# Both long attentions of a two-layer kernel: each front as one chunked stage, head 0's rows copied inside SBUF, the first maxima turned earlier

## The chip, the core and the metric

The kernel runs on one core of one Trainium2 chip. Times are device microseconds of that core. The kernel before took 1786.27 us (median of 3 runs, 1783.18 to 1790.97).

## The reference

The input is one sequence of 2048 tokens by 128 channels. Two layers follow. Each computes `x + s * silu(f)`, where `s` is a dense attention and `f` a second branch, both on a layer norm of `x`. What bears on the change is the front of each long attention:

```python
xn = _layernorm(x)
# layer 0 (_L0_attn_ref)
zn = (xn - mean) / sqrt(var + EPS) * ln_scale + ln_bias
q, k, v = zn @ w_qkv          # 16 heads of 8 channels
out = softmax(q k^T / sqrt(8)) v ; s = xn + out @ w_proj + b_proj
# f of layer 0: two layers of local attention (windows of 64) and gated feed-forward
x = x + s * silu(f)
xn = _layernorm(x)
# layer 1 (_L1_attn_ref): the same heads with a causal bias; f is a mixture of 8 experts, 2 taken
x = x + s * silu(f)
```

All 2048 tokens attend to all (layer 0) or to all earlier ones (layer 1).

## The kernel before, in words

The program is a row of stages. `stage` (line 42) gives each its own buffers and semaphores, and ends with a clearing of the semaphores and a barrier of all engines. Inside a stage every engine (SP for DMAs, GpSimd = POOL, TensorE, ScalarE = ACT, VectorE = DVE) has its own list of instructions in program order and waits on semaphores.

Tokens are cut into 16 tiles of 128 (`NT`), four tiles make a chunk of 512 (`CH`, `NC` = 4 chunks).

**Layer 0's front** is four steps. `load` (from line 1713) brings x and nine small tensors in and waits for all. `normalise` (L485) takes the layer norm over the input: DVE's statistics (L454, L457), POOL's root (L478, L481), DVE's scaling (L462). `project` (L499) does the second norm in the same way, turns the tokens (L537), widens them to channels by tokens with scale and bias on ACT (L561, L563), and multiplies by the weights of Q (four chunks) and then K (L545) and V (L551). Q and K are each split into three bf16 parts, one chunk at a time: first part on ACT (L568), the rest on DVE (L589), second part on ACT (L572), third on DVE (L594). SP stores the six parts, 512 KB each, into DRAM (L525), and waits for them. Then the attention stage begins with SP's loads of head rows from DRAM (`load_rows`, L201 and L203): for a head, three loads into QS and three into KS; each fills 24 partitions (3 groups of 8 rows, the head's 8 channels), 96 KB. Head 0's six loads come first, then a row of ones (L213), then head 1's six.

**Layer 1's front** begins with `gate_residual` (Silu on ACT, L1353, a product and a sum on DVE, L1360 and L1362), then `project` on x itself, without bias, and the same stores and loads.

**The attention stage** (from L124) works on steps: step g is head g // 4, query chunk g % 4. For each step it needs the maximum over the keys of each query. Max tiles (L314) write scores into three PSUM slots and DVE takes their maxima (L426, folded in L432); POOL splits the negated maximum in three bf16 numbers (L245 to L252); TensorE turns them (`transpose_max`, L330), ACT copies them out (L392, `m_rows`), and SP writes them with three small DMAs into three extra rows of QS (`load_max`, L209). Then units of 128 keys by 512 queries: product (L342), exponential on ACT (L401), product with V (L368), each four units. The max tiles run ahead of the units in an order that `max_plan` writes out by hand: a list for each unit, of tiles and turns. A turn comes a set number of items (tiles and units) behind the last tile of its step:

```python
            if k == len(mtiles) or mtiles[k][0] != mtiles[k - 1][0]:
                turns.append((mtiles[k - 1][0], items + TURN_LAG))
            if turns and items >= turns[0][1]:
                now.append(-1 - turns.pop(0)[0])
```

With `TURN_LAG` = 16, unit 0's list in layer 0 is tiles 0 to 31 and then the turn of step 0 (which has tiles 0 to 15), and the turn of step 1 stands at unit 8, 8 units ahead of its use. In layer 1 (causal, so that the first steps are short) it is tiles 0 to 19 and then the turn of step 0 (tiles 0 to 3). Step 1 begins there with unit 4, and its turn stands just ahead of that unit. `load_max` of all steps, `load_rows` of later heads and the loads of later stages' tables share SP's list, in the order of the steps. At the start of the stage POOL clears three areas (L271, L272, L274), and TensorE's first tile waits for that too.

## Time and profile before

| what | us |
|---|---|
| median of three runs | 1786.27 |
| the profiled execution | 1788.63 |
| its span | 1786.8 |
| layer 0: first x load issued; load stage over | 0.80; 10.2 |
| layer 0: first norm over; project's stage starts | 20.06; 20.8 |
| layer 0: attention stage starts; first max tile | 48.90; 59.40 |
| layer 0: first exponential's product | 81.87 |
| layer 1: gate stage starts; project's stage starts | 1199.37; 1207.41 |
| layer 1: attention stage starts; first max tile | 1234.44; 1244.84 |
| layer 1: first exponential's product | 1258.49 |

The span is cut in busy time of each engine: PE is TensorE's products, PEld its weight loads, SPq the DMA issues of SP. A row of the timeline gives start, length, engine, line, output and inputs, the number of merged instructions, and in brackets how long the engine was idle ahead of it and what ended that. A row of waits adds up such idle times: total, number, longest. PEclk and the granted clock are shares of TensorE's full clock.

### The profile page before, as it was taken

To read this page: it belongs to the slowest core of one execution; us is meant where nothing else is said; L and a number is where in the kernel's file an instruction comes from. 1 tells how busy PE (TensorE), PEld (TensorE's weight loads), DVE (VectorE), ACT (ScalarE), POOL (GpSimd) and SP (SyncE) were. 2 spreads that over 40 slices of the span, in tenths; PEclk is the share of its full clock that TensorE was granted. 3 is DMA by queue.
4 is the path that set the end of the run, shared out by engine and by line. 5 is a ranking of instruction groups with operands and counts; after the bars stand their busy time and mean duration, and the time that the engine had idled before them with its cause. 6 is when DMAs were issued, how large, how long until landed. Compare 5 with 4: busy or idle time off the path is not lost. (4 is left out here: it accounts for less than half of the span.)

```text
span 1786.8 us, 57692 instructions
## 1 busy us (share of the span) xinstructions
PE 1595.0 (89%) x23272; PEld 1010.1 (57%) x23272; DVE 1396.4 (78%) x2796; ACT 1253.8 (70%) x2835; POOL 851.6 (48%) x1326
## 2 busy tenths in 40 slices
PE   3599999999999999968996699674899999999888
PEld 2166566666666666556774477542455555555452
DVE  6589999999999999548874688545788888888444
ACT  3178888888888888738992599632578778778731
POOL 2024444444444444447862578311366766766710
PEclk9599999999999999989998999896799999999988
DMA  2100220000000000001110011102010000000000
GB/s 81 50 17 22 75 66 29 19 16 18 20 20 19 16 16 2 2 1 28 41 38 4 7 35 42 26 0 95 20 38 28 26 30 27 20 30 17 3 1 24
DMA packets 32638, 47.66 MB, mean 27 GB/s; under 512 B 13168, under 2 KB 20834, under 8 KB 32372
## 3 DMA queue, kind: packets, MB, share of 16 engines
q1 hardware_dynamic: 32372, 43.97, 8.0%
q8 instruction: 185, 3.03, 0.7%
q14 instruction: 81, 0.66, 0.1%
HBM read 27.04 MB, written 7.34 MB: 19 GB/s over the span
## 5 line engine op out<-in xcount | busy, mean ns | idle before, releaser
L426 DVE TENSOR_REDUCE mix_part_max<-mix_ps_max 128x1 f32<-128x512 f32 (+3 forms) x1664 | 985.4, 653 | 136.2 <-PE mix_ps_max L314 94.4
L401 ACT ACTIVATE mix_probs<-mix_ps_exp 128x512 f32<-128x512 f32 (+3 forms) x1664 | 829.8, 578 | 172.2 <-PE mix_ps_exp L342 125.5
L314 PE MATMUL mix_ps_max<-mix_KS,mix_QS 72*32 72x512 bf16 (+2 forms) x6656 | 713.2, 380 | 34.3 <-DMA mix_KS<-k_parts 31.1
L342 PE MATMUL mix_ps_exp<-mix_QS,mix_KS 75*32 75x512 bf16 (+3 forms) x6656 | 708.9, 373 | 17.3 <-DMA mix_QS<-mix_m_rows 16.5
L368 PE MATMUL mix_ps_out<-mix_probs,mix_v_head 128*32 128x512 f32 (+4 forms) x3584 | 446.1, 544 | 1.2 <-ACT mix_probs L401 0.9
L314 PEld LDWEIGHTS mix_ps_max<-mix_KS,mix_QS 72*32 72x32 bf16 x6656 | 265.5, 97 | 258.5 <-DVE mix_part_max L426 114.8
L342 PEld LDWEIGHTS mix_ps_exp<-mix_QS,mix_KS 75*32 75x32 bf16 x6656 | 290.4, 99 | 163.9 <-issue 85.0
L245 POOL CAST mix_m_cols<-mix_neg_max 128x4 bf16<-128x4 f32 x128 | 23.8, 186 | 506.6 <-DVE mix_neg_max L432 504.4
L368 PEld LDWEIGHTS mix_ps_out<-mix_probs,mix_v_head 128*32 128x32 f32 x3584 | 173.6, 112 | 25.2 <-issue 3.7
L264 POOL TENSOR_TENSOR mix_halves<-mix_outs,mix_lower 64x512 f32<-64x512 f32 x128 | 163.3, 1276 | 10.2
L268 POOL TENSOR_TENSOR heads_out<-mix_halves,mix_lower 32x512 f32<-32x512 f32 x128 | 163.1, 1274 | 10.2
L1026 ACT ACTIVATE local_probs<-local_ps_s,local_neg_max,local_inv_norm_q 128x128 f32<-128x128 f32 x256 | 113.3, 478 | 4.2 <-DVE local_neg_max L1097 4.2
L262 POOL COPY mix_lower<-mix_outs 64x512 f32<-64x512 f32 x128 | 77.6, 606 | 29.3 <-ACT mix_outs L409 13.2
L392 ACT ACTIVATE mix_m_rows<-mix_ps_exp 12x128 bf16<-12x128 f32 x128 | 33.4, 261 | 82.4 <-PE mix_ps_exp L330 67.2
L409 ACT ACTIVATE mix_outs<-mix_ps_out 128x512 f32<-128x512 f32 x128 | 76.8, 600 | 12.8 <-PE mix_ps_out L368 7.9
L266 POOL COPY mix_lower<-mix_halves 32x512 f32<-32x512 f32 x128 | 76.8, 600 | 8.1
L826 POOL TENSOR_TENSOR local_inv_norm_q<-local_norms_q,local_minus_half 128x8 f32<-128x8 f32 x32 | 63.8, 1993 | 2.7
L318 PE MATMUL mix_ps_max<-hide_later_keys,identity_bf 128*32 128x128 bf16 x1024 | 63.8, 226 | 0.0
L347 PE MATMUL mix_ps_exp<-hide_earlier_queries,identity_bf 128*32 128x128 bf16 x1024 | 63.2, 222 | 0.0
L1026 ACT ACTIVATION_READ_ACCUMULATOR local_probs<-local_ps_s,local_neg_max,local_inv_norm_q 128x1 f32 x256 | 58.0, 226 | 0.0
L811 POOL TENSOR_TENSOR local_straight_q<-local_straight_q,local_turned_q 128x512 f32<-128x512 f32 x32 | 40.8, 1276 | 34.3 <-DVE local_turned_q L1070 34.3
L635 DVE RECIPROCAL gather_inv<-gather_ps 128x16 f32<-128x16 f32 x32 | 8.3, 258 | 60.8 <-PE gather_ps L617 60.1
(212 smaller groups left out, 1968.5 us busy)
## 6 DMA issues: line engine op xcount, KB each, us to landing
mix_QS<-q_parts SPq DMA_DIRECT2D x96, 96.0 KB
mix_KS<-k_parts SPq DMA_DIRECT2D x96, 96.0 KB
local_v_shift<-local_v SPq DMA_DIRECT2D x62, 128.0 KB, 2.2
mix_QS<-mix_m_rows SPq DMA_DIRECT2D x384, 1.0 KB
q_parts<-proj_parts SPq DMA_DIRECT2D x6, 512.0 KB, 2.8
k_parts<-proj_parts SPq DMA_DIRECT2D x6, 512.0 KB, 2.9
wqkv<-in_wqkv SPq DMA_DIRECT2D x2, 768.0 KB
rot_cos<-in_rotary SPq DMA_DIRECT2D x2, 512.0 KB
```

The source lines that it names most:

```text
L262: nc.gpsimd.tensor_copy(lower[0:64, :], outs[64:128, g % OUT_SLOTS, :]).then_inc(halved, 1)
L264: nc.gpsimd.tensor_tensor(halves[:, :], outs[0:64, g % OUT_SLOTS, :], lower[:, :], ALU.add).then_inc(halved, 1)
L266: nc.gpsimd.tensor_copy(lower[0:VW, :], halves[VW:2 * VW, :]).then_inc(halved, 1)
L268: nc.gpsimd.tensor_tensor(mem.heads_out[VW * c:VW * (c + 1), h * CH:(h + 1) * CH], halves[0:VW, :], lower[0:VW, :], ALU.add).then_inc(out_ ...
L314: mm = nc.tensor.matmul(out[r, 0:n], QS[0:ROWS, s, i * P + r.start:i * P + r.stop], KS[0:ROWS, s, key0:key0 + n], start=True, stop=not masked)
L318: mm = nc.tensor.matmul(out[r, n - P:n], mem.ident_bf[:, r], mem.hide_later_keys[:, :], start=False, stop=True)
L342: mm = nc.tensor.matmul(out[r, 0:n], KS[0:KROWS, s, kb * P + r.start:kb * P + r.stop], QS[0:KROWS, s, c * CH + first * P:(c + 1) * CH], st ...
L368: mm = nc.tensor.matmul(ps_out[VW * j:VW * (j + 1), q0:q1], v_head[:, h % 2, units[four[key]][1], :], probs[:, b % PROB_SLOTS, key, q0:q1] ...
L401: nc.scalar.activation(probs[:, b % PROB_SLOTS, j, first * P:CH], ps_exp[unit_at[u] % EXP_SLOTS][:, 0:(TPC - first) * P], ACT.Exp, scale=S ...
L409: nc.scalar.activation(outs[:, g % OUT_SLOTS, :], ps_out[:, :], ACT.Copy).then_inc(out_taken, 1)
L426: nc.vector.tensor_reduce(part_max[:, g % 2, j, part:part + 1], ps_max[k % MAX_SLOTS][:, 0:n], AX.X, ALU.max).then_inc(max_taken, 1)
L1026: nc.scalar.activation(probs[:, i % 2, n, :], ps_s[:, half, j, :], ACT.Exp, bias=neg_max[:, n:n + 1], scale=inv_norm_q[:, i % 3, hd:hd + 1 ...
```

## The change

Each long attention's front becomes one stage, `project` in a new form, that works chunk by chunk; its five lists are written out below. QS and KS are allocated ahead of it (`Heads`), with three semaphores that the attention stage takes over. The parts of Q and K lie in the buffer `heads_out`, which the attention fills only later.

In layer 0 the stage also loads x (in four chunks from SP, from an input laid out with the tokens of a tile by partition, so that each partition reads one run of 2 KB) and the nine small tensors (from ACT), and does both norms: the input's scaling stays on DVE (`x_scale`), the second norm's moves to ACT (`scale`, with a shift that POOL works out in two operations more for each chunk). In layer 1 it does the gate: Silu on ACT, the product on POOL (`gate`), the sum on DVE (`add_gate`), the norm's scaling on DVE. K is made ahead of Q in each chunk, K's third part goes to POOL and Q's third parts stand last on DVE.

SP copies head 0's rows straight from the parts into QS and KS: 18 copies of 8 partitions by 4 KB, in place of head 0's six loads from DRAM, nine of K (after all four chunks of the first, second and third part) and nine of Q. The ones are loaded at the start. The six stores into DRAM move to the start of the attention stage, on ACT. SP waits for them behind the first `load_max`, then loads head 1's rows; POOL's first fold waits for them as well, since it writes over the parts.

The turn of step 0 comes 5 items behind its last tile (`FIRST_TURN_LAG`): behind tile 20 in layer 0 and behind tile 8 in layer 1. All other turns stay.

```diff
+FIRST_TURN_LAG = 5
...
-                turns.append((mtiles[k - 1][0], items + TURN_LAG))
+                turns.append((mtiles[k - 1][0], items + (TURN_LAG if mtiles[k - 1][0] else FIRST_TURN_LAG)))
...
+def parts_of(mem, n):
+
+    words = PARTS * T // 2
+    return mem.heads_out[:, n * words:(n + 1) * words].bitcast(BF16).rearrange("p (g t) -> p g t", g=PARTS)
...
-            load_rows(0)
-            load_rows(1)
             for g in range(STEPS):
                 load_max(g)
                 h, c = divmod(g, NC)
+                if g == 0:
+                    sp.wait_ge(heads.parts_stored, 2 * PARTS * 16)
+                    load_rows(1)
...
+                if g == 0:
+                    pool.wait_ge(heads.parts_stored, 2 * PARTS * 16)
...
+                if k == 0:
+                    pe.wait_ge(heads.first_loaded, FIRST_LOADS * 16)
...
+            for n, dram in enumerate((mem.q_parts_dram, mem.k_parts_dram)):
+                for g in range(PARTS):
+                    act.dma_start(dram[g], parts_of(mem, n)[:, g, :]).then_inc(heads.parts_stored, 16)
...
+def project(nc, mem, name, heads, src, xn, wide, w, first=None, gates=None):
...
+        @block.sync
+        def _(sp):
+            if first:
+                for c, (dst, dram) in enumerate(first[0]):
+                    sp.dma_start(dst, dram).then_inc(x_loaded[c], 16)
+            sp.dma_start(heads.KS[ROWS:KROWS, :, :], mem.ones[0:PARTS, :].unsqueeze(1).broadcast_to(
+                [PARTS, STACKS, T])).then_inc(heads.ones_set, 16)
+            for part, ready in enumerate((first_part[1], second_part[1], third_part[1])):
+                sp.wait_ge(ready, NC)
+                for g in range(PARTS):
+                    r = (g * PARTS + part) * HD
+                    sp.dma_start(heads.KS[r:r + HD, 0, :], parts[1][0:HD, part, :]).then_inc(heads.first_loaded, 16)
+            for g, ready in enumerate((first_part[0], second_part[0], third_part[0])):
+                sp.wait_ge(ready, NC)
+                for part in range(PARTS):
+                    r = (g * PARTS + part) * HD
+                    sp.dma_start(heads.QS[r:r + HD, 0, :], parts[0][0:HD, g, :]).then_inc(heads.first_loaded, 16)
...
+            def gate(c):
+                f, s = gates
+                t = slice(c * TPC, (c + 1) * TPC)
+                pool.wait_ge(activated, c + 1)
+                nc.gpsimd.tensor_tensor(s[:, t, :], s[:, t, :], f[:, t, :], ALU.mult).then_inc(gated, 1)
+
+            def third(n, c):
+                col = slice(c * CH, (c + 1) * CH)
+                pool.wait_ge(second_part[n], c + 1)
+                nc.gpsimd.tensor_tensor(parts[n][:, 2, col], rest[n][:, col], parts[n][:, 1, col],
+                                        ALU.subtract).then_inc(third_part[n], 1)
+
+            nc.gpsimd.memset(minus_half[:], -0.5).then_inc(half_set, 1)
+            pool.wait_ge(half_set, 1)
+            for i in range(NC + 3):
+                if i < NC:
+                    if first:
+                        x_root(i)
+                    else:
+                        gate(i)
+                if 1 <= i < NC + 1:
+                    root(i - 1)
+                if i >= 3:
+                    third(1, i - 3)
 
...
+            for c in range(NC):
+                pe.wait_ge(scaled, (c + 1) * TPC)
...
+                col = slice(c * CH, (c + 1) * CH)
+                pe.wait_ge(wide_ready, c + 1)
+                nc.tensor.matmul(ps[4 + c][:, :], wk[:, :], wide[:, col], start=True, stop=True).then_inc(k_made, 1)
+                nc.tensor.matmul(ps[c][:, :], wq[:, :], wide[:, col], start=True, stop=True).then_inc(q_made, 1)
...
+            def scale(c):
+                act.wait_ge(shifted, c + 1)
+                for i in tiles(c):
+                    nc.scalar.activation(xn[:, i, :], src[:, i, :], ACT.Identity, bias=shift[:, i:i + 1],
+                                         scale=rstd[:, i:i + 1]).then_inc(scaled, 1)
...
+            if first:
+                for dst, dram in first[1]:
+                    act.dma_start(dst, dram).then_inc(others_loaded, 16)
+                act.wait_ge(others_loaded, 16 * len(first[1]))
+            else:
                 for c in range(NC):
+                    t = slice(c * TPC, (c + 1) * TPC)
+                    nc.scalar.activation(gates[0][:, t, :], gates[0][:, t, :], ACT.Silu).then_inc(activated, 1)
+            for c in range(NC):
+                if first:
+                    scale(c)
+                if c:
+                    part_one(0, c - 1)
+                widen(c)
+                if c:
+                    part_two(1, c - 1)
+                part_one(1, c)
+            part_one(0, NC - 1)
+            part_two(1, NC - 1)
+            for c in range(NC):
+                part_two(0, c)
...
+            def add_gate(c):
+                t = slice(c * TPC, (c + 1) * TPC)
+                dve.wait_ge(gated, c + 1)
+                nc.vector.tensor_tensor(src[:, t, :], src[:, t, :], gates[1][:, t, :], ALU.add).then_inc(added, 1)
+                dve.wait_ge(added, c + 1)
...
+            for i in range(NC + 3):
+                if i < NC and first:
+                    x_take(i)
+                if 1 <= i < NC + 1:
+                    if first:
+                        x_scale(i - 1)
+                    else:
+                        add_gate(i - 1)
+                    take(i - 1)
+                if 2 <= i < NC + 2 and not first:
+                    scale(i - 2)
+                if i >= 3:
+                    part_rest(1, i - 3)
+                if i > 3:
+                    part_rest(0, i - 4)
+            part_rest(0, NC - 1)
+            for c in range(NC):
+                third(0, c)
...
+                    project(nc, mem, "proj0", heads, xn, zn, wide, w,
+                            first=([(x[:, t, :], a["x"][:, t, :]) for t in chunks], others, x,
+                                   (ls[:, 0:1], ls[:, 1:2])))
...
-            gate_residual(nc, mem, "gate0", f, o, x)
...
+                project(nc, mem, "proj1", heads, x, xn, wide, w1, gates=(f, o))
```

`x_take` and `take` are the statistics, `x_root` and `root` POOL's roots, `part_one`, `part_rest`, `part_two` and `third` the three parts; each does for one chunk what the lines named above did. The products with V follow K's rests, as before.

## Rows read from the trace of the kernel before

**Rows 1.** The page, busy time, share and number of instructions.
```profile
PE 1595.0 (89%) x23272; PEld 1010.1 (57%) x23272; DVE 1396.4 (78%) x2796; ACT 1253.8 (70%) x2835; POOL 851.6 (48%) x1326
```

**Rows 2.** Waits of TensorE, whole span: us in total, times, longest.
```profile
PE mix_ps_max L314 <- DMA mix_KS<-k_parts: 31.1, 2, 15.6
...
PE mix_ps_exp L342 <- DMA mix_QS<-mix_m_rows: 16.5, 6, 3.5
```

**Rows 3.** Timeline of project's stage in layer 0.
```profile
20.82 0.87 DVE L454 BATCH_NORM_STATS2 sums<-xn 128x6 f32<-128x128 f32 x4 [0.76 <-PEq L56]
...
22.55 1.01 POOL L481 TENSOR_TENSOR rstd<-rstd,minus_half 128x4 f32<-128x4 f32 x1
...
23.60 1.11 DVE L462 TENSOR_SCALAR zn<-xn,moments,rstd 128x128 f32<-128x128 f32 x4 [0.33 <-POOL rstd L481]
...
24.77 1.12 PE L537 MATMUL proj_ps<-identity,zn 128*128 128x128 f32 x4 [24.77 <-DVE zn L462]
...
25.92 0.78 ACT L563 ACTIVATE zn_wide<-proj_ps,ls 128x512 f32<-128x512 f32 x1 [3.86 <-PE proj_ps L537]
...
35.99 0.60 ACT L568 ACTIVATE proj_parts<-proj_ps 128x512 bf16<-128x512 f32 x1 [0.26 <-PE proj_ps L545]
```

**Rows 4.** Timeline of the start of layer 0's attention.
```profile
49.98 0.15 POOL L274 MEMSET mix_v_head<- 128x32 f32 x1
...
59.40 11.00 PE L314 MATMUL mix_ps_max<-mix_KS,mix_QS 72*32 72x512 bf16 x76 [15.58 <-DMA mix_KS<-k_parts]
```

**Rows 5.** Timeline of layer 1, from the gate stage to step 1.
```profile
1199.37 1.28 ACT L1353 ACT_TABLE_LOAD   x1 [7.39 <-PEq L56]
1200.67 2.19 ACT L1353 ACTIVATE f<-f 128x512 f32<-128x512 f32 x4
...
1244.84 0.30 PE L314 MATMUL mix_ps_max<-mix_KS,mix_QS 72*32 72x128 bf16 x4 [15.48 <-DMA mix_KS<-k_parts]
...
1248.32 0.20 POOL L252 TENSOR_TENSOR mix_m_cols<-mix_m_rest,mix_m_cols 128x4 bf16<-128x4 f32 x1
...
1258.49 0.62 PE L342 MATMUL mix_ps_exp<-mix_QS,mix_KS 75*32 75x512 bf16 x4 [3.45 <-DMA mix_QS<-mix_m_rows]
...
1265.68 0.62 PE L342 MATMUL mix_ps_exp<-mix_QS,mix_KS 75*32 75x512 bf16 x4 [2.76 <-DMA mix_QS<-mix_m_rows]
```

**Rows 6.** Timeline of the first turn in layer 0.
```profile
70.78 0.20 POOL L252 TENSOR_TENSOR mix_m_cols<-mix_m_rest,mix_m_cols 128x4 bf16<-128x4 f32 x1
...
78.50 0.27 ACT L392 ACTIVATE mix_m_rows<-mix_ps_exp 12x128 bf16<-12x128 f32 x1 [32.92 <-PE mix_ps_exp L330]
...
81.87 0.62 PE L342 MATMUL mix_ps_exp<-mix_QS,mix_KS 75*32 75x512 bf16 x4 [3.41 <-DMA mix_QS<-mix_m_rows]
```

**Rows 7.** Groups of instructions: busy us, mean ns of one, idle before.
```profile
L589 DVE TENSOR_TENSOR proj_rest<-proj_ps,proj_parts 128x512 f32<-128x512 f32 x16 | 10.5, 687 | 8.5 <-ACT proj_parts L568 8.5
...
L1556 ACT ACTIVATE moe_size<-moe_logits 128x128 f32<-128x128 f32 x1 | 0.3, 310 | 8.5 <-DVE moe_logits L1588 8.5
```

**Rows 8.** DMA: a store's KB and us to landing; two lines' issue times (ns).
```profile
out<-x SPq DMA_DIRECT2D x4, 256.0 KB, 2.3
...
L525 SPq DMA_DIRECT2D k_parts<-proj_parts x6: 319/320/320, 41.5 to 1230.9; - x6
...
L209 SPq DMA_DIRECT2D mix_QS<-mix_m_rows x384: 572/573/907, 78.8 to 1683.5; - x192
```

**Rows 9.** Stretches: length, busy us of PE, PEld, DVE, ACT, POOL, clock, DMA share, GB/s.
```profile
81.90:96.10 14.20, 14.20 (x121) 6.07 (x125) 7.86 (x12) 7.43 (x13) 0.00 (x0) 0.50 0.01 1
...
54.00:58.00 4.00, 0.00 (x0) 0.00 (x0) 0.00 (x0) 0.00 (x0) 0.00 (x0) 0.50 0.19 77
40.00:44.00 4.00, 3.82 (x33) 3.54 (x31) 4.00 (x7) 4.00 (x9) 0.00 (x0) 1.00 0.92 373
```

**Rows 10.** Timeline of a feed-forward stage, POOL and DVE side by side.
```profile
957.49 4.94 POOL L1202 TENSOR_TENSOR f<-f,b 128x512 f32<-128x512 f32 x4
957.55 4.96 DVE L462 TENSOR_SCALAR h<-h,moments,rstd 128x128 f32<-128x128 f32 x4 [0.41 <-POOL rstd L481]
```

281 lines of the change are left out of this document (145 added, 136 removed).

## The prediction, made before the changed kernel was run

> **What bounds the kernel now.** I read the busy times first: TensorE is busy for 89% of the span [rows 1], so the places to look at are those where it is not. TensorE's waits show them: two waits of 15.6 us on the DMA that brings head 0's rows, and 16.5 us in six waits on the rows of maxima [rows 2]. The timeline then shows the two openings. In layer 0 nothing runs on TensorE until its first transposes at 24.77 [rows 3], and the first tile of maxima comes at 59.40, after a wait of 15.58 [rows 4]. In layer 1 the gate stage begins at 1199.37 and the first tile comes at 1244.84: 45.5 us [rows 5]. Behind each opening TensorE goes through its advance tiles, turns the first maxima and then stands still for 3.41 and 3.45 us until they land [rows 5, 6]. So the ends are set by chains (DVE, POOL, ACT, TensorE, SP's queue), not by an engine that is full.
>
> **Durations used.** Statistics of a chunk (four tiles) take 0.87 and then a shorter fold, 1.2 together; POOL's root 1.01, 1.3 with the small operation ahead of it; a chunk's scaling on DVE 1.11; four transposes 1.12 at the low clock (0.56 at the high one); widening 0.78 in layer 0, 0.60 without bias; a 512-column product at the high clock follows the last after 0.60 + 0.26 = 0.86, at the low clock 1.72; a first part 0.60 [rows 3]. A rest is 0.69 on DVE, and a 128x128 activation on ACT 0.31 [rows 7]. A stage begins 0.76 after the last one ended (the idle time before 20.82) [rows 3], and TensorE's first tile waits for POOL's memsets, 1.3 us behind the stage's start [rows 4]. Hand-offs are 0.05.
>
> **Front of layer 0.** Three stages with two barriers become one. The first x chunk (256 KB) is asked for at 0.8. The store of the same size lands after 2.3 [rows 8]; with four chunks and ACT's nine small loads in flight I take 3.1, so 3.9. Then statistics 1.2, root 1.3, scale 1.1, statistics 1.2, root with two small operations more 1.9: the first shift is there at 10.8. From here each chunk is one ring through ACT, since ACT's list has the first part of K ahead of the next scale: scale 4 x 0.31 = 1.24, transposes, widening 0.78, K product, first part 0.60. At the low clock that is 1.24 + 1.12 + 0.78 + 1.72 + 0.60 + 0.25 = 5.7, at the high clock 4.3. I take chunk 0 low and the other three high: 10.8 + 5.7 + 12.9 = 29.4 for K's last first part. SP has waited for just that. It now issues 18 copies: nine of K, nine of Q. The later parts (second K about 1.4 later, Q's thirds 5 us later) are ready before SP gets to them, so the queue alone counts.
>
> **The price of a copy** shows in no row of before. It moves 8 partitions of 4 KB, 32 KB. Bounds: SP issues a store of 512 KB in 0.32 (0.36 with its gap); a copy of a few partitions inside SBUF, the rows of maxima, in 0.57, so 0.61 with its gap to the next [rows 8]. The row loads moved 77 GB/s at a DMA share of 0.19, which is 3 engines of 16, so 25.7 GB/s an engine [rows 9]; on one engine a copy would take 1.28. I take 0.61, the nearest in kind; ends 0.36 and 1.28. The Trainium skill (DMA: Bandwidth & Descriptors, on how many engines a DMA uses) says that the slowest dimension sets the number, which agrees with the 3 engines of the row loads and would give a copy 8. It also speaks against this change elsewhere (SBUF — State Buffer, the DMA port swizzle): partitions 0 to 7, the source of all 18, lie on two of 16 ports, so by its figures an estimate is 0.60 us a copy whatever SP issues.
>
> 18 x 0.61 = 11.0: SP ends at 40.4; V's products and copies are over by then. With 0.7 for the barrier and 1.3 for the memsets the first tile comes at 42.4 (the last copy is issued 2.6 ahead of that and has landed: the store of 256 KB took 2.3). Before: 59.4. Gain 17.0. Removed with it: the wait of all for the six stores and the six row loads behind the barrier.
>
> **Front of layer 1.** Table load 1.28 and one Silu 0.55 [rows 5] give 1.9 from the stage's start. The product by the gate goes to POOL, 1.24 each by the same shape [rows 10], and its second product starts as the first ends. Here is the cost that the change adds. Beside four such POOL operations, four DVE scalings took 4.96 instead of 1.11 [rows 3, 10]: they took turns. So DVE's add 0 starts at 4.5, not 3.2, and up to the end of its last scaling DVE has 4 adds (2.8), 4 statistics (4.9), 4 scalings (4.4), 3 rests (2.1) = 14.2, and four POOL products lie among them, for which I add 4.5. That ends at 23.2; transposes 0.56, widening 0.60, K 0.86, first part 0.60 and hand-offs: 26.0. Copies 11.0, barrier and memsets 2.0: 39.0 against 45.5. Gain 6.5. Without the turns it would be 22.5 instead of 26.0. The rows show scalings held up, not adds; I let an add of two SBUF tensors wait like them, and if adds do not wait, add 0 starts 1.3 earlier and the gain is 7.7. The Trainium skill (SBUF — State Buffer, two separate sides) has a DVE operation with two SBUF inputs wait for a GpSimd one too, which would make it 6.5.
>
> **First turn.** With a lag of 5 items, layer 0's turn stands behind tile 20 instead of tile 31. The split is done at 70.98, tile 20 is issued about 71.2, so nothing waits; copy and DMA take 3.4 from 78.50 to 81.87 [rows 6], so the rows land at 75.5, ahead of the last tile. The exponentials start behind the tiles, at 78.2 instead of 81.87: gain 3.7. In layer 1 the turn stands behind tile 8, about 1249.0, the split was done at 1248.52, and the wait of 3.45 goes, with the 0.3 of the turn: 3.7 [rows 5]. What is late next: step 1's maxima, for which TensorE waited 2.76 at 1265.68 [rows 5]. SP now waits ahead of them for the six stores (3.1 MB at 373 GB/s [rows 9], 8.4 us, about 10.5 behind the stage's start S) and issues head 1's six row loads: 590 KB at 77 GB/s are 7.7 us, over at S + 20. If the maxima's DMA comes out behind them, step 1 starts at S + 20.1, not S + 18.4: 1.7 is given back; ends 0 and 7.7. Layer 1's turn is worth 2.0. In layer 0 step 1 is 16 units on, and the loads are over by then. ACT's six store issues (2.2 us) are covered by the advance tiles, when ACT has nothing; POOL's first fold comes later than the stores.
>
> **The clock.** At each opening TensorE is at the low one of its two levels (0.50, that is 1.2 of 2.4 GHz), and it stayed there for 14.2 us of solid work after the exponentials began [rows 9]. Both openings still follow idle time, so I take the same low stretch again. If it rises at the old distance from the first tile, each turn gains half, 1.9; if the filled gap brings it forward by its own length, 1.9 more.
>
> **Sum**: 17.0 + 6.5 + 3.7 + 2.0 = 29.2. The profiled execution took 1788.6 (span 1786.8), so 1759.4; the median of the runs is 2.4 lower: **1757.0**.
>
> **Rivals.** (a) Copies are cheap, 0.36: 36 x 0.25 = 9.0 more, 1748. For: a large store is issued in 0.32. Against: the SBUF copies' own row. (b) The fronts' rings leave TensorE too little to do and the clock stays low: three chunks more at 5.7 (4.2), and in layer 1 about 4.5, 1766. For: it is idle while ACT works. Against: K and Q are 3.4 us in a row. (c) A copy is bound by one engine, 1.28: 36 x 0.67 = 24 back, 1781, no change. (d) Slower: the same place, but one engine reads and writes in turn, 2.56 a copy: 36 x 1.95 = 70, 1827. It decides from 0.61 + 29.2/36 = 1.42 a copy. Against: the row loads are no slower than 25.7 GB/s with DRAM at the far end. (e) The turn does not do what it says: the wait moves to the step after or head 1's rows are late; then 5.7 are lost, 1763.
>
> **Chances.** Forecast 0.50, (a) 0.17, (b) 0.14, (e) 0.08: all faster, 0.89. (c) 0.08; (d) 0.03. The range takes in (a) with the earlier clock at 1744, and (b) with (e) at 1773; (c) and (d) are left out. About 0.5% is what a measurement of this kernel tells from no change.
>
> **What would show it.** First tiles at about 42.4 and 39.0 behind the second stage's start; SP's copies 0.61 apart, back to back; DVE beside POOL's gate products; no wait ahead of the first exponential, and one of 4.5 instead of 2.76 before step 1 of layer 1. Wrong: copies landing 1 us or more apart, or the time between the first tile and the steady state longer than before.

## The result and the profile after

The changed kernel took 1776.72 us (median of 15 runs, 1768.18 to 1785.24), the kernel before 1789.22 in the same session (15 runs, 1781.67 to 1804.07): ratio 0.9931, 95% interval 0.9905 to 0.9958. That is 12.5 us faster; 29.2 were forecast, and 1776.7 lies above the range of 1744 to 1773. Beside other kernels in two other sessions the same two gave 1773.99 to 1795.15 (0.9875, interval 0.9834 to 0.9915) and 1770.42 to 1788.41 (0.990, 0.9887 to 0.9912). So the gain by the medians is 12 to 21 us and in no session 29, which only the end of the widest interval reaches. The execution profiled first took 1774.98. Of its page, the span and the busy times, beside [rows 1]:

```profile
span 1773.1 us, 57645 instructions
...
PE 1603.9 (90%) x23272; PEld 1008.8 (57%) x23272; DVE 1388.6 (78%) x2768; ACT 1260.3 (71%) x2851; POOL 867.2 (49%) x1345
```

TensorE's busy share goes from 89% to 90%. It was idle for 191.8 us of the span before and for 169.2 now, and busy for 8.9 us more; 4.9 of these lie in the last stages, at the low clock (see below).

The timeline of the changed kernel in layer 0's front (start, length, engine, line, output and inputs) answers to [rows 3]:

```profile
start us, us, engine line op out<-in xcount [idle before <-releaser]
...
11.69 1.28 ACT L643 ACT_TABLE_LOAD   x1 [11.69 <-POOL proj_shift L590]
...
12.98 1.65 ACT L643 ACTIVATE zn<-xn,proj_shift,proj_rstd 128x128 f32<-128x128 f32 x4
...
15.90 0.78 ACT L650 ACTIVATE zn_wide<-proj_ps,ls 128x512 f32<-128x512 f32 x1 [1.27 <-PE proj_ps L624]
...
16.73 2.07 PE L628 MATMUL proj_ps<-zn_wide,w 128*128 128x512 f32 x2 [0.87 <-ACT zn_wide L650]
...
18.84 0.60 ACT L657 ACTIVATE heads_out<-proj_ps 128x512 bf16<-128x512 f32 x1 [2.16 <-PE proj_ps L628]
...
21.72 0.78 ACT L650 ACTIVATE zn_wide<-proj_ps,ls 128x512 f32<-128x512 f32 x1 [0.27 <-PE proj_ps L624]
...
22.55 1.13 PE L628 MATMUL proj_ps<-zn_wide,w 128*128 128x512 f32 x2 [0.87 <-ACT zn_wide L650]
...
27.41 2.08 PE L628 MATMUL proj_ps<-zn_wide,w 128*128 128x512 f32 x2 [0.87 <-ACT zn_wide L650]
...
34.76 0.60 ACT L657 ACTIVATE heads_out<-proj_ps 128x512 bf16<-128x512 f32 x1 [1.07 <-PE proj_ps L628]
...
35.38 0.77 SPq L559 DMA_DIRECT2D mix_KS<-heads_out  x1
```

The chain runs through ScalarE's list. A table load of 1.28 us stands in it, behind the wait for the first shift. Four scalings take 1.65, not 1.24. Each chunk then repeats the same steps (scaling, transposes, widening, K's product, K's first part). The first parts of K end at 19.4, 24.3, 30.1 and 35.4, so the periods behind chunk 0 are 4.9, 5.8 and 5.2. K's product took 2.07 in chunk 0, then 1.13, 2.08 and 1.49. SyncE begins to copy at 35.38; 29.4 was forecast.

Then SyncE's last nine copies and the opening of the attention, to be set beside [rows 4]:

```profile
41.62 5.96 SPq L564 DMA_DIRECT2D mix_QS<-heads_out  x9
48.95 0.12 POOL L292 MEMSET mix_none<- 128x32 bf16 x1 [10.13 <-POOLq L56]
48.96 1.59 ACTq L436 DMA_DIRECT2D q_parts<-heads_out  x3
...
50.02 0.15 POOL L295 MEMSET mix_v_head<- 128x32 f32 x1
...
50.23 0.62 PE L337 MATMUL mix_ps_max<-mix_KS,mix_QS 72*32 72x512 bf16 x4 [9.76 <-POOL mix_v_head L295]
```

The copies take 0.66 to 0.69 each, the barrier and the start of the stage 1.37, the memsets with TensorE's start behind them 1.28; TensorE waited 9.76. The first tile is at 50.23 instead of 59.40.

The granted clock over stretches of the changed kernel (length, busy time of each engine, PEclk, DMA share, GB/s), beside [rows 9]:

```profile
core 0: us, PE busy (x) PEld busy (x) DVE busy (x) ACT busy (x) POOL busy (x), PEclk, DMA share, GB/s
16.00:18.00 2.00, 1.27 (x2) 0.76 (x3) 0.58 (x6) 0.68 (x1) 1.60 (x4) 1.00 0.00 0
28.00:30.00 2.00, 2.00 (x3) 0.67 (x2) 0.00 (x0) 0.47 (x1) 1.11 (x1) 0.50 0.00 0
42.00:44.00 2.00, 0.00 (x0) 0.00 (x0) 0.00 (x0) 0.00 (x0) 0.00 (x0) 1.00 0.33 49
50.23:68.99 18.76, 18.57 (x129) 3.62 (x133) 18.05 (x31) 0.27 (x1) 1.30 (x6) 0.50 0.42 167
69.00:78.20 9.20, 9.20 (x85) 3.42 (x81) 6.57 (x12) 5.04 (x9) 0.77 (x4) 0.50 0.13 49
78.20:82.00 3.80, 3.80 (x65) 2.20 (x61) 3.41 (x7) 3.02 (x6) 0.00 (x0) 1.00 0.01 1
1225.30:1235.20 9.90, 9.15 (x121) 3.46 (x125) 9.33 (x21) 1.55 (x2) 2.07 (x10) 0.50 0.77 304
1235.20:1255.80 20.60, 16.04 (x206) 8.22 (x202) 12.00 (x21) 6.93 (x15) 0.77 (x4) 0.50 0.08 31
1730.30:1747.40 17.10, 17.10 (x21) 4.13 (x20) 5.63 (x9) 0.60 (x1) 0.00 (x0) 0.50 0.00 0
```

The row from 28 us lies in chunk 2, at the low clock. In chunk 0 the row from 16 us says 1.00 although K's product took the time of the low clock, 2.07; the trace's record of the clock begins only at 20.2 us, so that row does not settle which it was.

From the first tile to the first exponentials' product are 18.76 us, 22.47 before [rows 4, 6]. TensorE counts as busy for 18.57 of them at 0.50, but DVE's maxima set the pace: DVE was busy for 18.05, and TensorE's weight loads (PEld) waited for it 30 times between 50 and 69.5 us, 15.1 us in all.

The clock is low for another 9.2 us, and in layer 1 for 20.6 us behind the exponentials' start. The last row lies in the last stages, which the change does not touch: 17.1 us at the low clock.

Layer 1, beside [rows 5]:

```profile
1187.00 2.49 POOL L596 TENSOR_TENSOR xnb<-xnb,f 128x512 f32<-128x512 f32 x2 [1.97 <-ACT f L672]
1188.30 1.73 DVE L712 TENSOR_TENSOR x<-x,xnb 128x512 f32<-128x512 f32 x1 [4.15 <-POOL xnb L596]
...
1191.27 0.66 DVE L712 TENSOR_TENSOR x<-x,xnb 128x512 f32<-128x512 f32 x1
...
1193.17 2.02 DVE L725 TENSOR_SCALAR xn<-x,proj_moments,proj_rstd 128x128 f32<-128x128 f32 x4
```

```profile
1225.31 0.30 PE L337 MATMUL mix_ps_max<-mix_KS,mix_QS 72*32 72x128 bf16 x4 [10.94 <-POOL mix_v_head L295]
...
1235.20 0.65 PE L365 MATMUL mix_ps_exp<-mix_QS,mix_KS 75*32 75x512 bf16 x4
...
1244.24 0.62 PE L365 MATMUL mix_ps_exp<-mix_QS,mix_KS 75*32 75x512 bf16 x4 [4.56 <-DMA mix_QS<-mix_m_rows]
```

The first add on DVE took 1.73 us, where one with nothing beside it took 0.66. It began as POOL's second product by the gate began and ended 0.54 behind that product's end (1189.49). The scaling at 1193.17, beside the third product, took 2.02 instead of 1.11. The first tile comes 39.1 us behind the first Silu (1186.22), 44.2 before. The wait ahead of the first exponentials is gone; that ahead of step 1's is 4.56, 2.76 before.

**Where the time went.** The kernel before was profiled twice and the changed one three times (three of the experiments are such repeats). Five stretches, in us; the gathering is the stage behind an attention that turns the heads' outputs back into tokens:

| stretch | before | changed | gain | forecast |
|---|---|---|---|---|
| start to first tile | 59.4, 58.6 | 50.2, 49.6, 49.7 | 9.1 | 17.0 |
| to layer 1's first Silu | 1141.3, 1136.8 | 1136.0, 1137.4, 1137.5 | 2.1 | 3.7 |
| to layer 1's first tile | 44.2, 44.7 | 39.1, 39.2, 39.1 | 5.3 | 6.5 |
| to the first product of the gathering | 455.6, 455.7 | 456.7, 454.6, 454.1 | 0.5 | 2.0 |
| to the end (the last stages) | 86.4, 88.5 | 91.1, 91.6, 88.5 | -3.0 | 0 |

The sum is 14.0 us, the difference of the mean spans (1785.5 and 1771.5). The second stretch spread by 4.5 us between the two profiles of one kernel, so its 2.1 is not clear of chance by itself. It can be cut at the first product of layer 0's gathering. Up to there, from the first tile, it took 711.1 and 708.1 us in the kernel before and 705.4, 707.3 and 707.1 in the changed one: 3.0 less on average.

### The profile page after: what moved, and what is told of

Read it like the earlier page. It is cut to its first block and busy times, and to the rows that moved or that the text cites. A ratio compares the mean times of both kernels' runs of the same rounds, so it can differ in the third digit from the quotient of the medians.

```text
span 1773.1 us, 57645 instructions
## 1 busy us (share of the span) xinstructions
PE 1603.9 (90%) x23272; PEld 1008.8 (57%) x23272; DVE 1388.6 (78%) x2768; ACT 1260.3 (71%) x2851; POOL 867.2 (49%) x1345
## 5 line engine op out<-in xcount | busy, mean ns | idle before, releaser
L391 PE MATMUL mix_ps_out<-mix_probs,mix_v_head 128*32 128x512 f32 (+5 forms) x3584 | 446.3, 545 | 1.3 <-ACT mix_probs L424 0.9
```

Source lines behind the costliest of these rows:

```text
L391: mm = nc.tensor.matmul(ps_out[VW * j:VW * (j + 1), q0:q1], v_head[:, h % 2, units[four[key]][1], :], probs[:, b % PROB_SLOTS, key, q0:q1] ...
```

## Experiments

All ratios are to the kernel before in the same session. Four kernels ran beside it in each of four further sessions, on three chips.

**1. The turn alone.**

```diff
-                turns.append((mtiles[k - 1][0], items + TURN_LAG))
+                turns.append((mtiles[k - 1][0], items + (TURN_LAG if mtiles[k - 1][0] else FIRST_TURN_LAG)))
```

(on the kernel before, FIRST_TURN_LAG = 5)

> The kernel before with the early first turn alone (five items behind its maxima instead of 16), nothing of the fronts. Theory: the turn's 3.7 us belong to it alone and stay in both layers, because head 1's rows and the first maxima keep the queue that they had: the first exponentials' product stands 18.8 us behind the first tile in layer 0 (22.5 before) and 9.9 in layer 1 (13.65 before), TensorE's wait for step 1's maxima in layer 1 stays under 3.0 us (2.76 before), and the time falls by about 7 us, ratio 0.996. Rival: fewer maxima are in hand when the exponentials begin, so DVE's maxima come short at the steps behind and the 7 us are given back: the first exponentials' product stands as early, but the wait at step 1 grows by 3 us or more and the ratio is 1.000. Rival on the clock: a shorter stretch of maxima alone makes the low clock last as much longer behind it, the ratio is 0.998 to 1.000.

Measured: 1784.87 to 1791.15, ratio 0.9949 (0.9921 to 0.9976). First exponentials 18.75 and 9.89 us behind the first tiles. TensorE's row at step 1 of layer 1:

```profile
1257.52 0.62 PE L343 MATMUL mix_ps_exp<-mix_QS,mix_KS 75*32 75x512 bf16 x4 [2.77 <-DMA mix_QS<-mix_m_rows]
```

The wait is that of before, 2.77. The theory holds: the turn is worth 6.3 us by the medians (4 to 14 by the interval), where about 7 were expected, and both rivals' ratios lie outside. In layer 1 the trace has 1.3 us given back: from the first tile to the gathering 453.1, which is 2.5 less than before and not 3.8.

**2. The fronts alone** (the changed kernel with FIRST_TURN_LAG = 16).

> The changed kernel with the first turn where it was (16 items behind its maxima): the two fronts alone. Theory: first tile at 50.2 us in layer 0 and 40.4 us behind the start of the stage in layer 1, as in the changed kernel, first exponentials 22.5 and 13.65 us behind it as before; the time is 5 to 7 us above the changed kernel, ratio to the kernel before 0.996 to 0.997. Since head 1's rows are then queued behind a turn that comes later, TensorE's wait for step 1's maxima in layer 1 is as long as in the changed kernel (4.6 us) or longer. Rival: the early turn gives nothing once the clock is counted (the low stretch starts earlier and ends at the same time): the ratio is that of the changed kernel, 0.993.

Measured: 1778.89, ratio 0.9931 (0.9902 to 0.9961), so the change less the turn saves 12 us. First tile 49.85, 39.2 us behind the Silu; exponentials 22.4 and 13.5 behind them. Step 1 in layer 1:

```profile
1249.10 0.62 PE L365 MATMUL mix_ps_exp<-mix_QS,mix_KS 75*32 75x512 bf16 x4 [5.32 <-DMA mix_QS<-mix_m_rows]
```

The wait is longer than in the changed kernel, as expected: head 1's rows queue behind a later turn. The stretch from layer 1's first tile to the gathering is 460.0 us, 454.1 to 456.7 with the early turn. That the turn adds something on top of the fronts is seen in the trace there; the times do not resolve it. By the ratio the rival is met, 0.993, and not the theory's 0.996; but the changed kernel's own ratio was 0.9931 in one session and 0.9875 in another. In layer 0, from the first tile to the first product of the gathering, the late turn has 708.1 us, and the three profiles with the early one 705.4 to 707.3.

**3. Layer 0's front alone** (gate stage, old `project` and old `attention` for layer 1).

> The changed kernel with layer 1 as before (gate stage, project stage with stores to memory, attention that reads all rows back), the early turn kept in both layers. Theory: layer 1's front is worth the 5.1 us that its first tile comes earlier less the 1.8 us by which step 1's maxima come late there: the time is 3 to 4 us above the changed kernel, ratio to the kernel before 0.995; the first exponentials of layer 1 stand 9.9 us behind its first tile and TensorE's wait for step 1's maxima there is under 3.0 us. Rival: the change in layer 1 costs more behind its first exponentials than it gains (a longer stretch at the low clock, 20.7 us against 15.4): then this kernel is as fast as the changed one or faster, 0.990 to 0.993. Of the last stages (from the gathering of layer 1's heads on): if their 91.1 us against 86.4 before are chance of the clock, they are 85 to 92 us here in no order; if the change makes them, near 91 us only in kernels with both fronts.

Measured: 1774.28, ratio 0.9888 (0.9855 to 0.9921). From the first Silu to the first tile 46.4 us (39.1 in the changed kernel), step 1's wait 2.77, from the first tile to the gathering 453.6 (455.1 on average): by the trace layer 1's front is worth 7.3 less 1.5. The 46.4 is itself longer than the 44.2 and 44.7 of the kernel before, whose code it is. By the time the front is worth nothing measurable: 0.995 was expected, and the kernel was as fast as the changed one, which is the rival's side. This stays open: the intervals are wider than 5 us.

**4. Fewer, larger copies.**

```diff
-                for g in range(PARTS):
-                    r = (g * PARTS + part) * HD
-                    sp.dma_start(heads.KS[r:r + HD, 0, :], parts[1][0:HD, part, :])...
+            for g in range(PARTS):
+                r = slice(g * PARTS * HD, (g + 1) * PARTS * HD)
+                sp.dma_start(heads.KS[r, 0, :], parts[1][0:HD, :, :])...
```

(and Q alike, one part broadcast to three rows)

> The changed kernel with head 0's rows in 6 copies of 24 rows instead of 18 of 8 rows (rows of a group ordered by channel and then part, K's behind its third part), nothing else. Theory: a copy costs its issue on the queue, 0.68 us, whatever it moves (head 1's reads of 24 rows took 0.67 to 0.76 each): K's three end near 41 us, Q's last is issued when its third part is done (41.2) and ends at 42, so the stage ends 5 us earlier, set by the copies of V and the last DVE third: first tile near 45 us in layer 0 and 35 us behind the stage's start in layer 1, time 10 us under the changed kernel, ratio 0.9875. Rival: the time of a copy goes with its rows (three times the bytes, 2.0 us each): the queue ends at 47 us or later as now and the ratio stays 0.993. Rival: the copies land later than the stage ends, TensorE's first tile waits for them by 2 us, and the gain is 3 us a layer.

Measured: 1772.77, ratio 0.9879 (0.9846 to 0.9912), and a first tile at 52.55, later than in the changed kernel. SyncE's issues, the stretch from 40 to 48 us, and TensorE's wait:

```profile
38.31 2.51 SPq L559 DMA_DIRECT2D mix_KS<-heads_out  x3
40.86 5.76 SPq L563 DMA_DIRECT2D mix_QS<-heads_out  x3
```

```profile
40.00:48.00 8.00, 0.00 (x0) 0.00 (x0) 0.56 (x1) 0.98 (x3) 0.01 (x1) 0.72 0.47 50
```

```profile
PE mix_ps_max L337 <- DMA mix_QS<-heads_out: 13.2, 1, 13.2
```

My theory fell. Six copies move 50 GB/s and eighteen moved 49 (the row from 42 us above), so 590 KB take 12 us either way; they only began 3 us later, since K's waited for its third part. A copy of 96 KB takes 1.92 us here, while one of 96 KB out of DRAM (head 1's, in the changed kernel) took 0.67 to 0.76 of the queue.

**5. The changed kernel again.**

> The changed kernel once more, unaltered, beside the three others of this call. Theory: the gain in the front of layer 0 and in front and turn of layer 1 comes back to 0.3 us (first tile 50.2, first exponentials 18.8 us behind it; in layer 1 first tile about 40 us behind its first Silu less 1.3, first exponentials 9.9 us behind it), and what varies is the clock: the last stages, from the first product of the gathering of layer 1's heads to the end, took 91.1 us in the changed kernel's first profile and 86.4, 86.4, 88.8 and 88.6 in four others; here 86 to 89. Rival: the change itself makes them long: 91 again. Ratio 0.990 to 0.993.

Measured: 1773.99, ratio 0.9875 (0.9834 to 0.9915). First tile 49.62, 39.2 us, 9.9 us; last stages 91.6, where 86 to 89 were expected and 91 was the rival's number. Experiment 9, the same kernel, has 88.5.

**6. Fewer bytes ahead of the first tile.** (`first_rows` copies 512 columns of one part of Q into its three groups of 8 rows at once; the rows of K are put in the same order.)

```diff
-                sp.wait_ge(ready, NC)
-                for part in range(PARTS):
...
+                sp.wait_ge(ready, 1)
+                first_rows(sp, mem, heads.QS, g, 0, heads.first_loaded)
...
+            for c in range(1, NC):
+                for g in range(PARTS):
+                    first_rows(sp, mem, QS, g, c, first_rest[c - 1])
```

> The changed kernel with only the first 512 columns of Q's rows of head 0 copied ahead of the first tile (three copies of 24 rows, 24 KB each), the other 1536 columns in nine such copies at the start of the attention; K's nine copies stay. Theory: copies out of the same 8 partitions run at 49 GB/s together, whatever their number (18 of 32 KB in 12.2 us; six of 96 KB as long), so the bytes ahead of the first tile set it: 369 KB instead of 590. K's end at 41.6 as now, Q's three are issued by 43.5, the stage ends 4.1 us earlier in each layer (first tile near 46.1 us, and 36.2 instead of 40.4 us behind the stage's start in layer 1), up to 1 us of it is given back in layer 1, where step 1's tiles want the second 512 columns 2.6 us behind the first tile; the time is 7 us under the changed kernel, ratio lower by 0.004. Rival: the queue's issue is the price (0.6 to 0.7 us each, whatever its size): 12 issues instead of 18 give the same 4 us ahead, but the nine behind take 5.4 us or more and the first maxima go through behind them: the second 512 columns land 4 us into the attention or later and TensorE waits 2 us or more in layer 1. Rival: the copies behind collide with the stores of the parts (420 GB/s): as that, in both layers.

Measured: 1766.69, ratio 0.9839 (0.9802 to 0.9875), 7.3 us under the changed kernel beside it. First tiles at 46.26 and 35.3 us behind the Silu. The first three small copies took 0.72 each; beside the stores the median was 0.99 and the longest 1.65. TensorE in layer 1:

```profile
1220.41 0.72 PE L351 MATMUL mix_ps_max<-mix_KS,mix_QS 72*32 72x512 bf16 x8 [3.57 <-DMA mix_QS<-heads_out]
...
1225.95 1.15 PE L351 MATMUL mix_ps_max<-mix_KS,mix_QS 72*32 72x512 bf16 x12 [1.66 <-DMA mix_QS<-heads_out]
```

The bytes ahead of the first tile set it, as the theory says. But in layer 1 TensorE waits 3.57 and 1.66 us for the rest of Q, as the first rival says; whether the small copies come late by their issue or by the stores beside them is not told apart. The 7.3 us are in part luck. Beside experiment 5, the trace has 3.4 us at the first tile, 3.9 in the stretch to layer 1's first Silu, where only the nine small copies at its start differ, and in layer 1 nothing (3.8 won ahead of the first tile, 4.1 lost behind it).

**7. Two queues.** Q's first and second part are copied by ScalarE's queue.

> The changed kernel with Q's first and second part copied from ScalarE's queue, behind its copies of V (from 41.6 us), and Q's third from SyncE's queue behind K's. Theory: the 590 KB are bound by the 8 partitions that they are read from, 49 GB/s over both queues: 12 us from 35.4, so the last lands at 47.5 to 48 us and the first tile stands at 50 us as in the changed kernel, ratio the same. Rival: each queue has its own 49 GB/s (or the issue of 0.68 us binds): SyncE's queue ends at 43.7 and ScalarE's at 45.7, the first tile comes 2 us earlier in each layer, ratio lower by 0.002.

Measured: 1772.81, ratio 0.9875 (0.9835 to 0.9915). The stretches 42 to 46 us:

```profile
42.00:44.00 2.00, 0.00 (x0) 0.00 (x0) 0.00 (x0) 0.00 (x0) 0.00 (x0) 1.00 0.54 57
44.00:46.00 2.00, 0.00 (x0) 0.00 (x0) 0.00 (x0) 0.00 (x0) 0.00 (x0) 0.52 0.48 51
```

Two queues together move 57 and 51 GB/s, as one does. The last issue ended at 43.53 on SyncE and at 46.13 on ScalarE, as the rival has it, yet the first tile waited for the copies until 49.14 and not until 48. It is not the queue that binds.

**8. Table and rows.**

```diff
+                act.wait_ge(half_set, 1)
+                nc.scalar.activation(spare[:, :], minus_half[:, 0:1], ACT.Identity)
...
-                if g == 0:
+                if g == (1 if causal else 0):
                     sp.wait_ge(heads.parts_stored, 2 * PARTS * 16)
                     load_rows(1)
```

> The changed kernel with two small edits that meet in no stage: in layer 0 ScalarE runs one activation of 1 column ahead of its first wait, so that the load of its table (1.28 us at 11.69 in the changed kernel) lies in the loading of x; in layer 1 head 1's rows are read back behind step 1's maxima and not ahead of them. Theory: the table is on the path of the first chunk, K's last first part comes 1.3 us earlier (34.1 instead of 35.4) and with it the first tile (48.9); in layer 1 TensorE's wait for step 1's maxima falls from 4.6 to under 3.0 us and the low clock ends as much earlier; together 3 us, ratio lower by 0.0015. Rival for the table: DVE and GpSimd set the ring by the third chunk and the 1.3 us are lost in it: K's last first part at 35.4. Rival for the rows: the maxima wait for GpSimd's split and not for the queue, and the wait stays at 4 us or more.

Measured: 1764.83, ratio 0.983 (0.9793 to 0.9868), 9.2 us under the changed kernel beside it. ScalarE in layer 0, and TensorE's waits from 1231 us:

```profile
5.37 1.28 ACT L670 ACT_TABLE_LOAD   x1 [5.37 <-issue]
...
11.91 1.65 ACT L644 ACTIVATE zn<-xn,proj_shift,proj_rstd 128x128 f32<-128x128 f32 x4 [5.04 <-POOL proj_shift L591]
```

```profile
PE mix_ps_exp L365 <- DMA mix_QS<-mix_m_rows: 3.4, 2, 2.8
```

The load is out of the chain, SyncE starts at 33.96 (34.81 and 35.38), the first tile is at 48.77. Step 1's wait is 2.8 again, and the low clock lasts 13.9 us behind the exponentials' start (17.1 to 20.6). Both theories hold, but of the time most is luck. Beside experiment 5, the trace has 12.7 us less: 0.9 us at the first tile, 0.7 in layer 1 behind its first tile, 4.4 in the stretch to layer 1's first Silu and 6.8 in the last stages (84.8); in the last two no edit acts.

**9. The changed kernel a third time.**

> The changed kernel a third time, unaltered, beside the three others of this call: the kernel before took 1789, 1791 and 1795 us in the three sessions so far, and the ratio of the changed one was 0.993 in the first and 0.9875 in the third. Theory: its own time hardly moves (1774 to 1777), so the ratio follows the kernel before's; 0.988 to 0.993. First tile at 49.6 to 50.3, 39.1 us between the first Silu of layer 1 and its first tile.

Measured: 1770.42, ratio 0.990 (0.9887 to 0.9912), first tile 49.66, 39.1 us. Its median lies 3.6 us under the lowest that was expected, so both kernels move between sessions.

**10. All edits together**, with 1024 columns of Q ahead in layer 1 and TensorE's wait for the memsets behind the first tiles.

> The changed kernel with what the runs so far point to: the table's early load, head 1's rows behind step 1's maxima in layer 1, of Q's rows of head 0 only the first 512 columns ahead of the first tile in layer 0 and the first 1024 in layer 1 (the copy of 512 alone made step 1's tiles wait 3.6 us there), and no wait of the first tile for the memsets. Theory: the queue is free by 42.2 in layer 0 (table 1.0 and copies 4.1 earlier than 47.6) and 3.1 earlier in layer 1, the barrier follows, the first tile waits for nothing behind it but the last copy's landing, so it stands at 44 to 45 us and 35 us behind the first Silu of layer 1; first exponentials 18.8 and 9.9 behind the tiles; TensorE's wait for step 1's maxima under 3.0; the time is 12 us under the changed kernel of this call, ratio to the kernel before lower by 0.007. Rival: earlier fronts only lengthen the low stretch of the clock behind them (the clock rose at 75.4 to 82.6 us in five kernels whose exponentials began between 65.0 and 72.3): half of it is lost, 6 us under.

Measured: 1773.41 (1760.33 to 1777.39), ratio 0.9897 (0.9867 to 0.9927). Up to the gathering it does most of what was expected: first tiles at 44.61 and 35.3 us behind the Silu, step 1's wait 2.8, gathering at 1670.45, against 1680.4 to 1682.0. Only the first exponentials of layer 1 come 11.4 us behind the first tile, not 9.9. Then the whole is lost in the last stages, 101.4 us, where one stretch reads:

```profile
1721.10:1755.30 34.20, 34.20 (x43) 8.73 (x42) 10.36 (x16) 1.20 (x2) 0.00 (x0) 0.50 0.03 8
```

**11. All edits, late turn** (FIRST_TURN_LAG = 16).

> The kernel of all edits with the first turn 16 items behind its maxima. Theory: the early turn brings the exponentials 3.7 us forward in each layer, of which the attention of layer 0 gives back little and that of layer 1 some 1 to 2 us (from the first exponentials to the first gathering product: 441.9 us before, 443.2 with the early turn alone, 444 to 447 in the changed kernels), so this kernel is 4 to 6 us slower than the one with all edits. Rival: the low clock behind the exponentials ends at its own time, the turn is worth nothing: the same time within 1 us.

Measured: 1766.21, ratio 0.9876 (0.9861 to 0.9891). At the gathering it is 4.3 us behind experiment 10 (1674.78), as the theory says, but only 1.3 behind the repeat of it (experiment 15); at the end it is ahead, with last stages of 89.1. The time, which was to be 4 to 6 us longer, is 7 shorter: what the turn is worth beside all edits is not shown by it.

**12. Other partitions read.** (On the kernel of experiment 7. Head 8's rows stand in for head 0's, so the output of head 0 is another one; it was executed once, for the trace.)

```diff
-                    act.dma_start(heads.QS[r:r + HD, 0, :], parts[0][0:HD, g, :])...
+                    act.dma_start(heads.QS[r:r + HD, 0, :], parts[0][64:64 + HD, g, :])...
```

> The kernel of two queues, but ScalarE's six copies of Q read partitions 64 to 71 instead of 0 to 7 (head 8's rows stand in for head 0's, which changes the output of head 0). There ScalarE's six and the last three of SyncE ran at one rate together and the first tile came at 49.14, waiting for the copies. Theory: the bound is the side that is read, 8 partitions: two sources run beside each other, ScalarE's six end 4.1 us after 41.5, their last lands near 46, and the first tile comes 1.5 to 2 us earlier than in the kernel of two queues, 47.2 us. Rival: it is the side that is written (or the engines behind the queues): 49.1 us as there.

The same two stretches as in experiment 7:

```profile
42.00:44.00 2.00, 0.00 (x0) 0.00 (x0) 0.00 (x0) 0.00 (x0) 0.00 (x0) 0.84 0.40 78
44.00:46.00 2.00, 0.00 (x0) 0.00 (x0) 0.00 (x0) 0.00 (x0) 0.00 (x0) 0.50 0.47 90
```

78 and 90 GB/s instead of 57 and 51, while the engines' busy share did not rise (0.40 and 0.47, against 0.54 and 0.48). The first tile comes at 47.68, though SyncE's copies began 0.95 later, and it waits for POOL's memsets and no longer for the copies. The theory holds: the side that is read binds. By the Trainium skill (SBUF — State Buffer, Door 1: The DMA port swizzle) partitions 0 to 7 lie on two ports and 64 to 71 on two others. Its figure of 27.2 GB/s a port gives an estimate of 54 GB/s for two ports; the runs agree with 49 to 57.

**13. TensorE kept busy in the ring.**

```diff
+            turn_nothing(20)
...
+                if c < NC - 1:
+                    turn_nothing(6)
```

> The changed kernel, where TensorE in layer 0's front also turns the identity matrix into an idle bank: 20 times while it waits for the first chunk and 6 times behind each of the first three chunks' products. The results of these are not read. Theory: the clock is low in the ring because TensorE idles, so with work in the gaps it stays at 1.00 from the first chunk on: K's product takes 1.13 us in all four chunks (2.08 in two of them before), chunk periods go to 4.9 us each, K's last first part comes 2 us earlier, at 33.0 instead of 34.8 to 35.4, and the first tile at 47.7. What is left against the forecast of 29.4 is then no clock but durations taken too short. Rival: the clock falls all the same (K's product 2.08 in one chunk or more): the added work changes nothing or delays the products by up to 1 us each, first tile 50 us or later.

Measured: 1771.63, ratio 0.9883 (0.9843 to 0.9922), first tile 48.48. The clock, and K's products with the first parts behind them:

```profile
16.00:20.00 4.00, 3.65 (x6) 1.52 (x7) 1.65 (x9) 1.85 (x5) 2.20 (x5) 0.57 0.00 0
20.00:34.00 14.00, 9.98 (x46) 5.64 (x45) 4.93 (x17) 10.84 (x23) 5.06 (x7) 1.00 0.00 0
```

```profile
16.35 2.06 PE L634 MATMUL proj_ps<-zn_wide,w 128*128 128x512 f32 x2 [0.87 <-ACT zn_wide L658]
...
18.44 0.60 ACT L665 ACTIVATE heads_out<-proj_ps 128x512 bf16<-128x512 f32 x1 [2.15 <-PE proj_ps L634]
...
22.15 1.12 PE L634 MATMUL proj_ps<-zn_wide,w 128*128 128x512 f32 x2 [0.87 <-ACT zn_wide L658]
...
27.02 1.13 PE L634 MATMUL proj_ps<-zn_wide,w 128*128 128x512 f32 x2 [0.87 <-ACT zn_wide L658]
...
31.89 1.12 PE L634 MATMUL proj_ps<-zn_wide,w 128*128 128x512 f32 x2 [0.87 <-ACT zn_wide L658]
...
33.06 0.60 ACT L665 ACTIVATE heads_out<-proj_ps 128x512 bf16<-128x512 f32 x1 [0.70 <-PE proj_ps L634]
```

From chunk 1 on the clock stays at the high level and each chunk takes 4.87 us. In chunk 0 it fell all the same (K's product 2.06), behind the added work; so the theory holds for three chunks of four. K's last first part ends at 33.66, 1.1 to 1.7 us earlier (33.0 was expected, and 47.7 for the first tile). About 0.5 of this comes from chunk 0's transposes, which took 0.66 instead of 1.09. So the clock cost that much, and 4.87 against the forecast's 4.3 is durations taken too short.

**14. The kernel before again.**

> The kernel before, unaltered, for a second profile. Theory: what differs between profiles is the clock alone: first tile 59.4 to 59.8 us; from the first Silu of layer 1 to its first tile 44.2 or 45.9 us (44.2 with 17.1 us at the low clock there in the first profile, 45.9 with 20.4 in the kernel with the early turn alone); last stages 85 to 92 us, longer if a long low stretch falls into them. Ratio 1.000 within 0.3%. Rival: only kernels with the changed fronts have long low stretches in the last stages: 86.4 again.

Measured: 1790.74, ratio 0.9986 (0.996 to 1.0013); first tile 58.55 (59.4 to 59.8 expected), 44.7 us, last stages 88.5, within the theory's 85 to 92 and over the rival's 86.4.

**15. All edits again.**

> The kernel of all edits once more. Its six runs fell into two groups, 1760 and 1773 to 1777 us, and the profile of the slower kind had 34 us at the low clock in the last stages, which then took 101.4 us. Theory: that stretch is chance: up to the gathering of layer 1's heads it again stands 10 us ahead of the changed kernel (1670.5 against 1680.4 to 1682.0), and most runs are near 1761; ratio 0.985. Rival: this kernel's times bring the long stretch on: again most runs at 1773 to 1777, ratio 0.990.

Measured: 1768.94, ratio 0.9848 (0.9808 to 0.9889), three runs at 1760.2 to 1764.0 and three at 1773.9 to 1774.0; gathering at 1673.5, last stages 88.7. Half and half: neither side of the expectation holds.

**16. Table and rows again.**

> The changed kernel with the table's early load and head 1's rows behind step 1's maxima in layer 1, once more. Theory: 4 us ahead of the changed kernel up to the gathering of layer 1's heads (1674.9 against 1680.4 to 1682.0, so 5 to 7 in profiles); its ratio of 0.983 had luck in the last stages (84.8 us): 0.986 to 0.988 here. Rival: the gain was all luck of the clock: 0.990 or more.

Measured: 1766.97, ratio 0.9847 (0.9814 to 0.988); gathering at 1675.0, last stages 86.4. The ratio is a little better than expected. Up to the gathering it stands 5.4 to 7.0 us ahead of the changed kernel's three profiles, as expected. Beside the changed kernel itself it ran in one session only (experiment 8), and all edits together tie with it here (0.9848).

## Why the prediction was wrong

Faster was right. The amount was not: 12.5 us of 29.2. By the table above 15.2 us are missing: 7.9 in the front of layer 0, 1.2 in that of layer 1, 3.1 in the turns and 3.0 in the last stages.

**Front of layer 0: 9.1 us instead of 17.0; this step failed.** The sum forecast K's last first part at 29.4, and it came at 35.4. In the first profile's terms: the first shift 0.8 late; ScalarE's table load 1.3, which the sum had in layer 1 and left out here, though in the kernel before it stands at the start of layer 0's project stage too (1.28 us at 20.78); chunk 0 0.8 over its 5.7, and the others 0.6 each over 4.3 (four scalings 1.65 instead of 1.24, and the hand-offs); and the low clock in chunks 2 and 3, 1.3 (0.6 and 0.7 in the other two profiles). The last is the layer 0 half of rival (b), which I had priced at 4.2; with the gaps filled the whole front was 1.1 to 1.7 shorter (experiment 13). Behind it come 1.2 for the copies and 0.65 for the barrier.

**The price of a copy** was right in size (0.66 to 0.69 for 0.61), by luck, and wrong in kind. I took it from the issue of small copies. At 32 KB a copy that price and the one of the 8 partitions read happen to be nearly equal: a copy of 24 KB took 0.66 at least. With fewer or parallel issues (experiments 4, 7) it is the partitions that bind, and experiment 12 shows it. The Trainium skill's port swizzle (SBUF — State Buffer, Door 1: The DMA port swizzle), which stood beside the sum, named the mechanism, with an estimate of 0.60. It would have said what experiment 6 found: send fewer bytes, not fewer copies. Rivals (a), (c) and (d) are out. So is (e): the first waits went, and step 1's wait in layer 1 is 4.56 where 4.5 was forecast.

**Front of layer 1: 5.3 instead of 6.5.** K's last first part is 25.65 behind the stage's start (26.0 forecast), but by two errors that cancel. DVE was held up less than the 4.5 of the sum (the first add by 1.07, two scalings by 0.9 and 0.8), and its last scaling ended 21.55 behind the start, not 23.2. What follows took 4.1, not 2.8, because the last transposes stood behind Q's product of the chunk before. The rest is the copies (12.1 for 11.0) and the barrier.

**First turn.** Both waits went, 3.7 us each in the trace. Alone, where the new fronts' later row loads are not in its way, it gives 6.3 us for the 7 expected. Step 1's maxima in layer 1 ended TensorE's wait 20.2 us behind the stage's start; 20.1 was forecast. Beside the fronts less of it arrives: 5.7 were forecast, and by the trace it is 3.0 in layer 0 up to the gathering, and 0.5 in layer 1.

**The clock.** I took the same low stretch behind the exponentials as before: 14.2 us in layer 0, 15.4 in layer 1. The three profiles have 9.2, 14.2 and 14.0 in layer 0, and 20.6, 17.3 and 17.1 in layer 1, where TensorE now waits 4.6 us in the middle of it. What the stretch in layer 0 costs can be read over all 18 profiles: from the first exponentials to layer 0's gathering it is 688.3 to 688.8 us in the six where the low clock lasted 14.0 to 14.4, and 685.6 to 687.0 in eleven of the twelve where it lasted 7.9 to 10.4 (experiment 7, the twelfth, has 688.6 and one low stretch more). So a longer stretch takes back 1 to 3 us of a turn. In layer 1, experiment 8 takes 1.8 of the wait away, and the stretch is 13.9 and 13.8 in its two profiles. That shows that the two go together, not which way each acts.

**The last stages** cost 3 us more in the profiles, and the forecast had nothing on them. Their code is the same in all kernels; what the forecast put at nothing is how much the clock varies there. Over 18 profiles they took 84.8 to 101.4 us, and the difference is stretches at the low clock of 3.4 to 34 us, while TensorE is busy throughout. The kernels without the new front in layer 1 had 86.4, 86.4, 88.5 and 88.8; those with it 84.8 to 101.4, in no order of their edits. Whether the change raises the chance of a long stretch stays open, since the four are too few, but the record of the runs gives no sign of it. The mean granted clock was 0.944 or less in 23 of the 74 runs of the kernel before that have it on record and in 6 of 26 of the changed one, and the runs of the kernel before spread as far (1781.67 to 1804.07).

## What to carry to other kernels

Add up a chain that repeats (here the ring of four chunks) from rows of the same operation in the same place, table load and hand-offs included: 0.6 us missed in a period, times four, was a third of the miss in layer 0's front. Ask of a copy inside SBUF which partitions it reads and how many bytes must be there before the first consumer; the number of issues and of queues did not matter here at 32 KB a copy or more, while a copy of 24 KB still cost 0.72. Where a change frees a wait, look at what the same queue sends next: putting head 1's rows behind step 1's maxima took the wait back to 2.8 us in two lines.

## What the runs showed of the hardware

Copies of 32 KB or more that read 8 partitions moved 49 to 57 GB/s in all, from one queue or two, as 18 or as 6; with 8 other partitions read beside them, 78 and 90. A queue's copy of 24 KB took 0.66 us at least. TensorE, counted as busy for 18.57 of 18.76 us, stayed at the low clock for all the maxima ahead of the first exponentials (the row from 50.23), with its weight loads waiting for DVE. In the last stages it did so for 34 us with the same products that in other executions ran at 1.00.
